# Pair messages summed by selection matmuls in a four-layer graph kernel on eight cores

## What was changed

- `messages`: the stationary operand is a block of 128 pairs of H, the moving one W2 (128 columns), so pairs come out on partitions; 8 matmuls a unit for 2 before.
- The product is a plain tensor_tensor with rf (R2). The sum over j, the square of the distance and the bias b2 come from new matmuls `sums`: 8 a unit, each 128 partitions by 32 columns of squared distances against 128 columns, in four strips of 32 output partitions of one PSUM bank. `gate`, `total` over 1024 columns and the DMA of squares fall away. One small copy per tile takes the sums out; `lead` turns them (fill "x").
- Softplus is one function of ScalarE for Exp and Ln.
- Of each tile's distances after the first, the second half is shifted and squared by GpSimd, the first by ScalarE as before; there are 2 Gaussian buffers for 3.
- Attention: a set's 16 `inputs` matmuls go over all four tiles of 32 rows in turn, where before they went in two halves over two of them; three slots of two banks for two.
- The small chains have one PSUM bank for two, and all orders are placed by a new plan. The start loads the first distances in four pieces first of all.

```diff
+SIZES = (4, 4)
+GROUPS = len(SIZES)
+FIRST = tuple(sum(SIZES[:g]) for g in range(GROUPS))
+GROUP_OF = tuple(g for g in range(GROUPS) for _ in range(SIZES[g]))
+GT = max(SIZES)
 COLS = GT * P
 LN2 = float(np.log(2.0))
 OFFSETS = np.linspace(0.0, CUTOFF, NG, dtype=np.float32)
@@ -50,24 +53,21 @@
 
 PARTS = PAIRS // BANK
...
+STEPS = STRIPS * TILES * I_STEPS
+G_BUFS, H_BUFS, PR_BUFS = 2, 5, 3
+POST_BANK, Y_BANK = 4, 6
+FIRST_PIECES, PIECES = 4, 2
+SQUARES_AFTER, GAUSS_AFTER = (2, 4), (3, 5)
 
 
 BLOCK, A_BLOCK = 16, 8
 A_BLOCKS = NODES // A_BLOCK
 SETS = 4 * TILES
-GROUP_SETS = 4 * GT
-OUTER_BUFS, SI_BUFS = 4, 4
-Z_BANK, FILL_BANK, N_BANKS = 4, 6, 2
-QUADS = GT // 2
+OUTER_BUFS, SI_BUFS, IN_SLOTS = 4, 4, 3
+Z_BANK, FILL_BANK = 6, 7
 
 B_ROWS = ("mean", "var", "r2", "m2", "svar", "sr2", "sm2", "d4", "rstd", "ir2", "im2",
           "w1", "w2", "w3", "n1", "n2", "i1", "i2", "z", "zm", "ratio",
...
+TILE_AT = (12.0, 50.7, 82.3, 110.7, 139.1, 172.5, 200.9, 229.3, 257.2, 277.5)
+SETS_AT = (322.2, 334.6, 349.4, 361.8, 373.4, 384.0, 394.0, 404.0, 418.8, 430.5)
+LAGS = {"filters": 0.0, "softplus": 1.0, "messages": 3.1, "product": 3.5, "sums": 4.3, "total": 4.7,
+        "inputs": 0.0, "silu": 0.9, "dots": 1.6, "outer": -2.0, "weights": 2.5}
+
...
-    ("lead", 0, "pe"): (199.7, 212.2, 216.6, 223.3, 223.3),
...
+    ("lead", 0, "sp"): (223.5, 287.0),
+    ("lead", 0, "gp"): (284.8,),
+    ("lead", 0, "pe"): (152.9, 154.8, 157.8, 259.5, 268.9, 270.8),
+    ("lead", 0, "act"): (154.1, 155.9, 259.5, 268.1, 270.0, 270.8, 275.2, 278.5),
+    ("lead", 0, "dve"): (186.4, 223.5, 243.8, 259.5, 267.5, 272.1, 272.1, 272.5, 274.0, 274.6, 275.2, 276.0, 276.9, 277.2,
+        277.5, 278.0, 278.8, 279.5, 280.2, 280.7, 281.4, 282.1, 282.6, 284.0, 284.8, 286.2),
+    ("pair", 0, "sp"): (296.0, 314.4, 314.4, 318.6),
+    ("pair", 0, "gp"): (291.8, 298.7, 312.9, 313.8),
+    ("pair", 0, "pe"): (287.0, 288.8, 290.1, 291.8, 293.9),
+    ("pair", 0, "act"): (288.0, 288.8, 289.6, 290.9, 292.9, 294.9, 303.6),
+    ("pair", 0, "dve"): (287.0, 287.9, 288.4, 288.9, 289.8, 291.8, 293.4, 295.5, 295.5, 296.9, 298.7, 299.1, 303.6, 307.1,
+        309.9, 311.1, 312.5, 313.4),
+    ("lead", 1, "sp"): (304.4, 332.0),
+    ("lead", 1, "gp"): (329.3,),
...
+    ("mix", 0, "pe"): (347.1, 415.0, 419.4, 421.9, 424.7),
...
+    ("last", 0, "pe"): (453.9, 455.8, 462.0, 463.8, 465.9, 468.0, 470.1),
...
+    ("mix", 1, "pe"): (472.2, 486.3, 488.1, 490.0, 492.8),
...
+    ("last", 1, "pe"): (522.0, 523.8, 529.8, 531.6, 533.8, 535.9, 538.0),
...
-        def load_squares(q):
-
-            if q >= SQ_BUFS:
-                SP.wait_ge(s_gate, 2 * (q - SQ_BUFS + 1))
-            tile, part = q // 4, q % 4
-            for graph in range(2):
-                src = adj_sq[2 * tile + graph:2 * tile + graph + 1, part * 2 * BANK:(part + 1) * 2 * BANK]
-                SP.dma_start(SQ[q % SQ_BUFS][:, graph, :], src.broadcast_to([P, 2 * BANK])).then_inc(s_sq[q % SQ_BUFS], 16)
-
...
-        def gate(n, graph):
-
-            q, k = n // 2, gate_of(n, graph)
-            if k == 0:
-                GP.wait_ge(i_out, 1)
-            if k == BANK // P * PARTS:
-                GP.wait_ge(i_out_late, 1)
-            GP.wait_ge(s_sq[q % SQ_BUFS], (q // SQ_BUFS + 1) * 32)
-            if k >= GATE_BUFS:
-                GP.wait_ge(s_prod, 2 * (n - GATE_BUFS + 1) + graph + 1)
-            first = n // PARTS * P + graph * NODES
-            rf = rfT[:, first:first + NODES].unsqueeze(1).broadcast_to([P, I_ROWS, NODES])
-            GP.tensor_tensor(by_pair(GATE[k % GATE_BUFS][:]), rf, by_pair(SQ[q % SQ_BUFS][:, graph, :]), ALU.mult
-                             ).then_inc(s_gate, 1)
+        for n, buf in enumerate((fAV, fAB, fBT)):
+            then(GP.memset(buf[:], 0.0), (f["zero"], n))
+
+        def own_rows():
+
+            arrived(GP, "as")
+            GP.wait_ge(i_halves, 1)
+            then(GP.tensor_tensor(ASM[:].rearrange("p s b i -> p (s b) i"),
+                                  AS[:].rearrange("p s b -> p (s b)").unsqueeze(2).broadcast_to([P, STEPS, 2]),
+                                  own_half[:].unsqueeze(1).broadcast_to([P, STEPS, 2]), ALU.mult), (i_rows, 0))
+
+        def squares(n):
+
+            tile, part = n // PARTS, n % PARTS
+            before(GP, s_sel, n - PARTS + 1)
+            src = ASM[:, STRIPS * tile:STRIPS * (tile + 1), 2 * part:2 * part + 2, :]
+            lanes = A2[:].rearrange("p s b c -> p s (b c)")[:, :, 68 * part:68 * part + 68].rearrange("p s (b c) -> p s b c", b=2)
+            GP.tensor_tensor(lanes[:, :, :, 0:2], src, src, ALU.mult).then_inc(s_a2, 1)
+
+        def squares_of_distances(tile):
+
+            half = piece(tile, 1)
+            GP.wait_ge(s_adj[tile % G_BUFS], 32 * (tile // G_BUFS + tile % G_BUFS))
+            GP.wait_ge(i_off, 1)
+            GP.tensor_scalar(half, half, cols["off"][:], None, ALU.add).then_inc(s_less, 1)
+            GP.wait_ge(s_less, tile)
+            GP.tensor_tensor(half, half, half, ALU.mult).then_inc(s_far, 1)
+
+        def squares_in_one(tile):
+
+            before(GP, s_total, tile - 1)
+            src = ASM[:, STRIPS * tile:STRIPS * (tile + 1)].rearrange("p s b i -> p s (b i)")
+            GP.tensor_tensor(A2C[tile % 2][:], src, src, ALU.mult).then_inc(s_a2c, 1)
+            GP.wait_ge(i_r2, 2 * (tile // (TILES // 2) + 1))
+            GP.wait_ge(i_weights, 1)
+            GP.tensor_tensor(RB2[tile % 2][:], R2[:, tile], rows["b2"][:].unsqueeze(1).broadcast_to([P, 2, P]), ALU.mult
...
             tile, part = n // PARTS, n % PARTS
-            if part % 4 == 0:
-                PE.wait_ge(s_gauss, 2 * tile + part // 4 + 1)
-            if n >= 2:
-                PE.wait_ge(s_exp, n - 1)
             for graph in range(2):
-                last = PE.matmul(pre(n)[:, graph, :], W1two[halves[graph], :],
-                                 G[tile % G_BUFS][halves[graph], part * BANK:(part + 1) * BANK], start=True, stop=True)
+                last = PE.matmul(by_halves(pre(n)[:, graph, :]), W1two[halves[graph], :],
+                                 by_half(G[tile % G_BUFS][halves[graph], :])[:, :, part * HALF_PART:(part + 1) * HALF_PART],
+                                 start=True, stop=True)
             last.then_inc(s_pre, 1)
+
+        def by_halves(ap):
+            return ap.rearrange("p (h c) -> p h c", h=2)
 
         def messages(n):
 
             PE.wait_ge(s_ssp, n + 1)
             for graph in range(2):
-                m = 2 * n + graph
-                PE.matmul(post(m), W["W2T"][:], H[n % H_BUFS][:, graph, :], start=True, stop=True).then_inc(s_post, 1)
-
-        def inputs(p):
-
-            s, h = p // 2, p % 2
+                before(PE, s_prod, 2 * (n - 1) + graph + 1)
+                for k in range(BLOCKS_A_UNIT):
+                    last = PE.matmul(post(graph)[:, k, :], H[n % H_BUFS][:, graph, k * P:(k + 1) * P], W["W2T"][:],
+                                     start=True, stop=True)
+                last.then_inc(s_post, 1)
+
+        def strip(n):
+            return PS[32 * n:32 * n + 32, Y_BANK, 0:P]
+
+        def sums(n):
+
+            tile, part = n // PARTS, n % PARTS
+            PE.wait_ge(s_prod, 2 * n + 2)
+            PE.wait_ge(s_a2, n + 1)
+            if part == 0:
+                before(PE, s_yout, tile)
+            for k in range(2):
+                for st in range(STRIPS):
+                    last = PE.matmul(strip(st), A2[:, st, 2 * part + k, :], PR[n % PR_BUFS][:, st // 2, st % 2 * 2 + k, :],
+                                     start=part == 0 and k == 0, stop=False, skip_group_check=True)
+            last.then_inc(s_sel, 1)
+            if part == PARTS - 1:
+                PE.wait_ge(s_a2c, 2 * (tile + 1))
+                for st in range(STRIPS):
+                    last = PE.matmul(strip(st), A2C[tile % 2][:, st, :], RB2[tile % 2][:, st // 2, :],
+                                     start=False, stop=True, skip_group_check=True)
+                last.then_inc(s_total, 1)
...
+        def inputs(s):
+
             tile, k = s // 4, s % 4
             n = tile % 2
-            if s == 0 and h == 0:
-                PE.wait_ge(s_exp, UNITS)
-            if k == 0 and h == 0:
+            if s == 0:
+                PE.wait_ge(s_ssp, UNITS)
+                PE.wait_ge(s_prod, 2 * UNITS)
+            if k == 0:
                 PE.wait_ge(s_rows[n], (tile // 2 + 1) * 16 * 16)
             PE.wait_ge(s_outer, 2 * s + 2)
-            before(PE, s_silu, p - 1)
+            before(PE, s_silu, 2 * s - 1)
             for j in range(2):
                 for u in range(2):
-                    for c in (2 * h, 2 * h + 1):
-                        last = PE.matmul(PS[:, c, (2 * j + u) * P:(2 * j + u + 1) * P],
+                    for c in range(4):
+                        last = PE.matmul(slot(2 * s + c // 2)[:, c % 2, (2 * j + u) * P:(2 * j + u + 1) * P],
                                          ROWS[n][rows_of(c), 2 * k + u, j, :],
```

(129 more changed lines are left out.)

922 lines of the change are left out of this document (444 added, 478 removed).

## What the kernel has to compute

```python
# layer 0: filters over all pairs
g = exp(coeff * (e[..., None] - offsets) ** 2)                 # (b, i, j, 64)
h = softplus(einsum('bijg,fg->bijf', g, W1) + b1) - LN2
Wf = (einsum('bijf,gf->bijg', h, W2) + b2) * A[..., None]
rf = einsum('bjd,fd->bjf', r, Wa)                              # r = relu(layernorm(x))
y = einsum('bjf,bijf->bif', rf, Wf * A[..., None])             # rf * Wf * A^2, summed over j
y = (softplus(einsum('bif,df->bid', y, Wd1) + bd1) - LN2) @ Wd2.T + bd2
x = x + y
# layer 1: attention over all pairs, in hyperbolic space
h = proj(mobius_add(proj(mobius_matvec(W, relu(layernorm(x)))), hyp_bias))
x_loc = clip(logmap(h_i, h_j)); x_self = logmap(h, h)
a = silu(concat(x_self, x_loc) @ att_w1.T + att_b1)            # per pair
att = sigmoid(a @ att_w2.T + att_b2)
support = sum_j(att * x_loc * mask)
x = x + log/exp maps of (mlp(concat(x_self, support)) + x_self)
# layer 2: normalised adj @ relu(layernorm(x)) @ W + b, added to x
# layer 3: mean of messages along adj, concat, @ W_upd, added to x
```

## Baseline

| | |
|---|---|
| time, median of 2 runs (us) | 560.78 (555.11 to 566.45) |
| the profiled execution: its time, and its span on the slowest core (us) | 562.53, 560.8 |
| busy PE, DVE, ACT, POOL (us) | 415.2, 350.0, 330.4, 221.5 |
| share of the span in the chain that ended last: PE, DVE, issue, DMA | 28%, 27%, 17%, 9% |
| `messages` L784, `filters` L774 (PE busy us) | 145.2, 81.1 |
| `gate` L665 (POOL), `product` L1734 and `total` L1741 (DVE) (busy us) | 150.3, 94.4, 77.2 |
| softplus: Exp L1008, Ln L1012 (ACT busy us) | 70.9, 73.2 |
| attention: `inputs` L800, `dots` L818 (PE), `silu` L1020 (ACT) (busy us) | 83.3, 46.9, 68.9 |
| DMA `f_sq<-adj_sq`: issues, KB each; all bytes moved | 64, 512; 68.88 MB |
| last `messages`, first and last `inputs` in the chain (us from start) | 283.00, 313.51, 475.25 |

### One profiled run, no edit

How to read it: one execution, slowest core, us unless ns; L and a number is a source line. 1 busy time by engine, 2 the same in 40 slices (tenths; PEclk the granted TensorE clock), 3 DMA queues, 4 the chain that set the end, 5 groups by cost and what they waited for, 6 DMA issues and landing times.

```text
span 560.8 us, 6574 instructions; the slowest of 8 cores (552.1 to 560.8 us)
## 1 busy us (share of the span) xinstructions
PE 415.2 (74%) x2114; PEld 197.9 (35%) x2114; DVE 350.0 (62%) x813; ACT 330.4 (59%) x406; POOL 221.5 (40%) x170
## 2 busy tenths in 40 slices
PE   0643789999899765686879897988399989573225
PEld 0211222323233311331212564554265665342224
DVE  6310487888789899899998548892002084536743
ACT  3815959999898756383745478585143476322320
POOL 2060285949578533354556420534313222201120
PEclk9885988999999965799689787887655795666556
DMA  7999989989999960355225404273627150210010
GB/s 172 187 209 178 236 170 283 193 266 219 273 235 242 239 216 21 95 150 150 75 84 93 78 19 77 54 155 65 100 45 97 30 64 2 64 31 0 1 28 20
DMA packets 51537, 68.88 MB, mean 123 GB/s; under 512 B 15792, under 2 KB 41648, under 8 KB 50352
## 3 DMA queue, kind: packets, MB, share of 16 engines
q1 hardware_dynamic: 51504, 68.47, 54.4%
HBM read 63.48 MB, written 4.72 MB: 122 GB/s over the span
## 4 chain that ended last, share of the span: by engine, by line
PE 28%; DVE 27%; issue 17%; DMA 9%; SPq 8%; POOL 6%; ACT 4%; DVEq 0%; POOLq 0%; ACTq 0%
PE PS L800 9%; PE PS L784 5%; POOL f_gate L665 5%; DVE f_prod L1734 4%; PE PS L818 4%; DMA f_gauss<-in_adj 4%; DVE b_small L1222 4%; PE PS L774 3%; DMA f_sq<-hw_d 2%; PE PS L832 2%; SPq L514 2%; DVE yT L1741 2%; SPq L473 2%; DVE b_small L1226 2%; SPq L517 1%
## 5 line engine op out<-in xcount | busy, mean ns | idle before, releaser
L665 POOL TENSOR_TENSOR f_gate<-rfT,f_sq 128x1024 f32<-128x1024 f32 x64 | 150.3, 2376 | 140.2 <-DMA f_sq<-adj_sq 82.8
L784 PE MATMUL PS<-f_h,w_W2T 128*128 128x512 f32 x256 | 145.2, 681 | 32.7 <-DVE f_prod L1734 32.3
L1734 DVE SCALAR_TENSOR_TENSOR f_prod<-PS,c_b2l,f_gate 128x512 f32<-128x512 f32 x128 | 94.4, 743 | 50.3 <-PE PS L784 43.4
L1020 ACT ACTIVATE f_h<-PS,c_att_b 128x1024 f32<-128x1024 f32 x64 | 68.9, 1112 | 55.3 <-PE PS L800 55.3
L800 PE MATMUL PS<-f_gauss,f_sq 32*128 32x128 f32 x1024 | 83.3, 357 | 20.7 <-DMA f_sq<-hw_d 11.2
L800 PEld LDWEIGHTS PS<-f_gauss,f_sq 32*128 32x128 f32 x1024 | 74.3, 252 | 57.0 <-issue 25.2
L774 PE MATMUL PS<-f_gauss,W1two 64*128 64x512 f32 x256 | 81.1, 714 | 16.5 <-ACT f_h L1008 16.5
L784 PEld LDWEIGHTS PS<-f_h,w_W2T 128*128 128x128 f32 x256 | 44.6, 203 | 129.2 <-issue 58.7
L1008 ACT ACTIVATE f_h<-PS,c_b_less 128x1024 f32<-128x1024 f32 x64 | 70.9, 1110 | 24.0 <-PE PS L774 23.9
L1741 DVE TENSOR_REDUCE yT<-f_prod 128x16 f32<-128x1024 f32 x64 | 77.2, 1208 | 0.0
L1012 ACT ACTIVATE f_h<-f_h,c_one_less 128x1024 f32<-128x1024 f32 x64 | 73.2, 1145 | 0.1
(11 more groups left out here) (249 smaller groups left out, 394.5 us busy)
## 6 DMA issues: line engine op xcount, KB each, us to landing
f_sq<-adj_sq SPq DMA_DIRECT2D x64, 512.0 KB, 11.0
f_gauss<-in_adj SPq DMA_DIRECT2D x14, 1024.0 KB, 15.0
f_sq<-hw_d SPq DMA_DIRECT2D x128, 64.0 KB
f_gauss<-in_adj SPq DMA_DIRECT2D x4, 512.0 KB, 6.6
hw_d<-b_xc SPq DMA_DIRECT2D x4, 256.0 KB, 3.5
hw_d<-b_sq SPq DMA_DIRECT2D x4, 256.0 KB, 5.4
b_x<-in_x SPq DMA_DIRECT2D x2, 256.0 KB, 4.5
x_d<-b_x SPq DMA_DIRECT2D x2, 256.0 KB, 3.1
```

The lines of the kernel that those rows point to most:

```text
L665: GP.tensor_tensor(by_pair(GATE[k % GATE_BUFS][:]), rf, by_pair(SQ[q % SQ_BUFS][:, graph, :]), ALU.mult).then_inc(s_gate, 1)
L784: PE.matmul(post(m), W["W2T"][:], H[n % H_BUFS][:, graph, :], start=True, stop=True).then_inc(s_post, 1)
L1020: A.activation(SI[p % SI_BUFS], PS[:, first:first + 2, :].rearrange("p b n -> p (b n)"), ACT.Silu, bias=cols["att_b1"][:]).then_inc(s_silu, 1)
L1734: V.scalar_tensor_tensor(PR[q % PR_BUFS][graph][:, cols_of], post(m), cols["b2l"][:], GATE[k % GATE_BUFS][:, cols_of], AD, MU).then_inc(s_ ...
```

## Expected

PE alone was to bound layer 0, ending at 257 us; attention was to run from about 320 to 426, and a tail of about 112 made the sum 538 us, range 498 to 572.

## Measured

The edit cost 13.1% of the run time.

The changed kernel takes 631.2 us (median of 12 runs), the kernel before 566.57 us (median of 10): a ratio of 1.1307, 95% interval 1.1245 to 1.1368. It is slower by 13%; the prediction was 538 us, faster.

What follows compares the result with a forecast made beforehand.

Steps and rivals of the forecast that it cites:

- The price of a unit of layer 0: Layer 0 on PE: 1.06 us of filters, 1.78 of messages and 0.75 of sums, about 3.6 us a unit.
- the feared way to a slower kernel: Layer 0: short matmuls don't hide weight loads, a unit costs 4.3 us, kernel takes 578; slower by over 2% given 0.17.
- The start of layer 0: Layer 0: first tile done near 50 us, 56 more units need 202 and the drain 5, so it ends at 257.
- The gap behind layer 0: Between layer 0 and attention: most of lead 0 and all of pair 0 wait; attention starts at about 320 us.
- Attention: Attention: inputs per set halve from 3.10 us, a set takes about 3.3, 32 sets 106, ending at 426 us.
- The tail: After attention: one PSUM bank and serial mix 0, last 0, mix 1, last 1 make 84 us about 112.
- the four steps: Whole kernel: layer 0 ends at 257 us, attention starts at about 320 and ends at 426, tail about 112.

## Looking back

### Why the prediction was wrong

**The main cause is the order of the small chains, not their work or that of the new matmuls.** The changed kernel's own operations in another order took 568.5 us, a ratio of 1.0185 to the kernel before where the change as made has 1.1307; a late order alone made the kernel before 8% slower (605.8 us). Against the kernel before, the change won 20 us in layer 0 and 48 from the first `inputs` to group 1's attention weights. It lost 73 in the gap between layer 0 and attention, and 66 behind the weights: together the 71 us. The two wins nearly make good the first loss, so that the weights of group 1 are ready at 487.9 us, nearly as before the change (482.4); the second is what shows in the time. The weights are sent at 549.5, because their transfer stands behind group 0's output store. Moving the transfer ahead of the store is not enough: with that, with lead and pair of group 0 put into layer 0 and with mix and last of group 0 placed earlier, the kernel took 593.3 us; the weights waited 0.5 us, and mix 1 still waited for last 0 on the other engines. With group 0's mix put right behind its own attention as well, last 0 was through at 482 and the tail was 87 us: that is the order that took 568.5. What costs is that mix and last of group 0 run behind attention and one after the other. The kernel before had last 0 behind attention as well, but interleaved with mix 1 (GpSimd has steps of last 0 at 482.2 and 506.8 and of mix 1 at 494.1 and 505.5), and needed 78 us.

**The price of a unit of layer 0 was right, in part by luck.** The forecast was 3.6 us: 1.06 of filters, 1.78 of messages, 0.75 of sums. Measured were 3.62: 1.06, 1.98 and 0.58, with PE busy 60.00 us of 60; messages were priced 0.20 too low and the sums 0.17 too high. So short matmuls with a stationary operand each, the feared way to a slower kernel (a unit of 4.3 us), cost 0.07 us a unit. By the Trainium skill, "TensorE: Matmul & The Clock Gate", Measured speedup vs the span model, four matmuls of K=32 and 512 columns packed by rows were measured at a speedup of 3.07. No run here has that case unpacked. The nearest is attention, whose 16 `inputs` matmuls of K=32 took 1.72 us at full clock in two halves over two row tiles each, and take 1.17 over four in turn, a gain of 1.5 for twice the tiles. The sums are packed by columns instead: eight of them take 0.58 us in four strips of 32 columns, and the eight unpacked messages, which move as many columns but have 128 stationary ones each, 1.98 us, 3.4 times as long.

**The start of layer 0 was the first error.** The step said that the first tile is done near 50 us and 56 units remain. Not one tile of eight units but three units were done at 60 us (48 records of messages, 16 a unit). ScalarE's Squares of the next distances stand in its order ahead of the first tile's softplus, and those distances landed at 32.8 and 49.2 us. The kernel before had done three by 58.8 us too, which its trace could have shown. So 61 units of 3.62 us came after 60 us, 221 us, and with a few stalls layer 0 ended at 291 and not at 257. That is 34 us of the miss, and it is why the new layer 0 gained 20 us and not 50.

**It also was no gain in itself.** The step, which had layer 0 end some 50 us earlier, compared the new unit with the whole of the old stage, chains included. The fair comparison is without chains: with lead and pair of group 0 moved behind it, the old kernel's last messages start at 260.4 us, the new one's at 291.0. A unit now takes PE 3.62 us for 2.97. With the chains inside, the new one needs until 302.7 and the old one until 310.9, a gain of 8 us. The new form frees VectorE, which is of use only if the order puts something there; the change took the chains out.

**The gap behind layer 0 was foreseen, and taken somewhat short:** lead and pair of group 0 were to delay attention by 63 us, and took 76 (291 to 367), in part since their coefficients and 32 row loads are issued one behind another by SyncE, from 344.6 to 366.5.

**Attention:** the four row tiles were to halve the 3.10 us of a set's inputs; at the same granted clock they take a third off (3.10 to 2.09 at 0.50, 1.72 to 1.17 at 1.00). A set was to take 3.3 us all told and, at full clock, takes 2.5 where nothing holds it (for instance 447.08 to 449.57 in the chain). But the first nine, beside the chains of group 1, took 3.2 each, and the wait in the middle, which the forecast dropped, remained: PE waited 13.5 us, to 432.3, for group 1's rows. With the shorter waits it took 116 us for the 106 of the forecast.

**The tail was the second error.** The step named the serial order of mix 0, last 0, mix 1 and last 1, and the one PSUM bank, but priced both together at 28 us on top of the 84 of before. From the last inputs to the end it is 149 us, not 112: 65 on top of the 84, and not 28. Mix 0 stood in the open with last 0, since its attention weights, ready at 436.5, were sent at 460.8 behind row loads, and the two took the 61.5 us from 488 to 549.5 before mix 1 could begin. The one bank is not what costs most of it: the order that took 568.5 us has it too, and its tail is 87 us. Together the four steps miss by 34, 13, 10 and 37 us, which is the 94 us between 538 and 632.

**What stays open** is the last 1.85% of the best order. It may be the 38 us hole before group 1's attention, again a wait for lead 1 and pair 1 and for their coefficients in SyncE's queue, or the fuller PE of layer 0. The lack of the second bank and of the third Gaussian buffer was not tested by itself. Whether any order makes this form faster than the kernel before was not shown; the best one tried did not.

### What to carry to other kernels

When a change frees an engine, ask what the static order will let it do there; here the chains that could have used VectorE in layer 0 were moved out of it. Price a saturated stage against the old stage with the same company, and count its units from when its first data has landed. At the end of a pipeline of groups, the first group's last stages must not stand in a row ahead of the last group's: they belong earlier, or interleaved with them, on the DMA-issuing queue too. Here group 1's weights waited 61.6 us behind a store of group 0, and when that wait was gone, the other engines still held them behind last 0.

### What was not expected of the hardware

GpSimd takes 5.44 us for a tensor_scalar of 128x2048 with a per-partition operand, and 3.60 us for the tensor_tensor of the same shape (whose two inputs are the same tensor), so the operation with one tensor less is the slower one. ScalarE takes about 2.0 us for the same square with its bias (the chain of after has 2.00 us at 49.27). The work was off the critical path: neither line is in the chain from 60 us on, and GpSimd is busy 25%.

One function for softplus saves ScalarE a pass and costs table loads: 31 ahead of Exp and softplus in the changed kernel, 1.28 us each, 39.7 us in all, where the whole kernel before has 17. The Trainium skill, "ScalarE: Activation LUTs", What ACT_TABLE_LOAD costs, has 1283 ns for one, and the trace has 1283. The page adds a drain of about 1380 ns to every switch, which this trace does not have: the ACTIVATE ahead of a load ends at 153.69 and the load starts at 153.71, and behind the load that ends at 151.16 the next ACTIVATE starts at 151.17. Once layer 0 is under way they cost nothing, as ScalarE is busy 41 of 60 us and PE sets the pace; at its start two of them stand in the chain (52.29 and 55.51), 2.6 us.
